# Reading the second feed-forward weight as float32 where it is used, in place of a bf16 copy made in an earlier stage

### What does this kernel compute?

```
xn = layernorm(x)                       # x: (2, 4096, 2048)
# attention branch
q, k, v = conv3(xn @ Wq.T), conv3(xn @ Wk.T), xn @ Wv.T
kv = k * v
y  = (irfft(rfft(kv) * rfft(ssm_kernel)) + kv * D_skip) * q
attn = y @ Wo.T + bo
# feed-forward branch
h = xn @ W1.T                           # W1: (8192, 2048)
a = gelu(clip(round(h / 0.1)) * 0.1)
ffn = a @ W2.T                          # W2: (2048, 8192)
out = x + attn + ffn
```

### Which lines change?

Phase 2b no longer copies W2: its two buffers, its semaphores and all 128 jobs go. In phase 5 each chunk is read straight from the float32 tensor w2T and cast to bf16 by the transfer. Since the cast is done on GpSimd's queue, odd chunks move there from the sync queue. Chunk size, buffers, matmuls and their order stay.

```diff
@@ _phase2b
-    gWC = [bld.dsem(f"p2bgWC{i}", "gpsimd") for i in range(2)]
-    xWC = [bld.dsem(f"p2bxWC{i}", "sync") for i in range(2)]
...
-        wcb = [sb(f"p2b_wc{i}", (128, 1024)) for i in range(2)]
-
-        CW2 = min(1024, D)
-        w2jobs = [(r, cc) for r in range(g.DFF // 128) for cc in range(D // CW2)]
-        w2state = {"n": 0, "val": {0: 0, 1: 0}}
-
-        def emit_w2(n):
-            for _ in range(n):
-                if not w2jobs:
-                    return
-                r, cc = w2jobs.pop(0)
-                wpar = len(w2jobs) % 2
-                if w2state["n"] >= 2:
-                    bld.wait(rec, "gpsimd", xWC[wpar], w2state["val"][wpar])
-                v = bld.dma(rec, "gpsimd", gWC[wpar], wcb[wpar][:, :CW2],
-                            env["w2T"][r * 128:(r + 1) * 128,
-                                       cc * CW2:(cc + 1) * CW2])
-                bld.wait(rec, "sync", gWC[wpar], v)
-                bld.dma(rec, "sync", xWC[wpar],
-                        env["w2_bf"][r * 128:(r + 1) * 128,
-                                     cc * CW2:(cc + 1) * CW2],
-                        wcb[wpar][:, :CW2])
-                w2state["val"][wpar] = bld.c[xWC[wpar]]
-                w2state["n"] += 1
...
-            emit_w2(2)
-        emit_w2(len(w2jobs))
@@ _phase5
-    gW2 = [bld.dsem(f"p5gW2{i}", ("gpsimd", "sync")[i % 2]) for i in range(2)]
+    gW2 = [bld.dsem(f"p5gW2{i}", "gpsimd") for i in range(2)]
...
                 par = fc % 2
-                weng = ("gpsimd", "sync")[par % 2]
                 if fc >= 2:
-                    bld.wait(rec, weng, "T", w2_tok[(eo, fc - 2)])
+                    bld.wait(rec, "gpsimd", "T", w2_tok[(eo, fc - 2)])
                 elif eo >= 1:
-                    bld.wait(rec, weng, "T", w2_tok[(eo - 1, FCH - 2 + fc)])
-                v = bld.dma(rec, weng, gW2[par], w2c[par][:, :],
-                            env["w2_bf"][fc * 128:(fc + 1) * 128,
-                                         eo * EOSZ:(eo + 1) * EOSZ])
+                    bld.wait(rec, "gpsimd", "T", w2_tok[(eo - 1, FCH - 2 + fc)])
+                v = bld.dma(rec, "gpsimd", gW2[par], w2c[par][:, :],
+                            env["w2T"][fc * 128:(fc + 1) * 128,
+                                       eo * EOSZ:(eo + 1) * EOSZ])
                 bld.wait(rec, "tensor", gW2[par], v)
```

### What does the profiler show before the change?

One profiled execution on the slowest core, in us unless ns is written; L12 is line 12 of the kernel. 1 busy time (PEld: TensorE's weight loads), 2 busy tenths in 40 slices (PEclk: granted clock), 3 DMA queues, 4 the chain that ended last, 5 costly groups with the idle time before them and its releaser, 6 DMA issues. The chain is left out here.

```text
span 5857.3 us, 52815 instructions; the slowest of 8 cores (5796.8 to 5857.3 us)
## 1 busy us (share of the span) xinstructions
PE 3417.8 (58%) x18322; PEld 1795.0 (31%) x18560; DVE 1402.5 (24%) x2784; ACT 413.6 (7%) x791; POOL 652.7 (11%) x1212
## 2 busy tenths in 40 slices
PE   3777732999972500065674774753276666656555
PEld 1333312888861200022232331321032222222222
DVE  0111130445441300002203113030017777310111
ACT  0111100222210100000000000000011111000000
POOL 0000010111110011111212112111000000011111
PEclk9899966999986855598897997976589999989888
DMA  8778778122117566678596785945131111121222
GB/s 173 191 186 191 177 198 126 30 37 45 30 16 105 112 130 129 138 206 202 145 224 161 184 216 137 215 140 118 27 77 47 51 51 47 44 76 53 72 76 74
DMA packets 426306, 681.64 MB, mean 116 GB/s; under 512 B 233024, under 2 KB 270912, under 8 KB 396480
## 3 DMA queue, kind: packets, MB, share of 16 engines
q0 software_dynamic: 120032, 437.42, 35.7%
q1 hardware_dynamic: 306016, 240.83, 14.2%
HBM read 612.46 MB, written 172.49 MB: 134 GB/s over the span
## 5 line engine op out<-in xcount | busy, mean ns | idle before, releaser
L835 PE MATMUL ps<-p_kvg,p_tf 128*128 128x512 bf16 x3199 | 756.7, 393 | 754.4 <-DMA p_kvg<-kv_sp 512.5
L360 PE MATMUL ps<-p_ssm,p_tf 128*128 128x512 bf16 x2133 | 524.5, 407 | 275.7 <-ACT p_kb L377 181.9
L835 PEld LDWEIGHTS ps<-p_kvg,p_tf 128*128 128x128 bf16 x3264 | 320.2, 100 | 1190.5 <-issue 854.7
L1124 PE MATMUL ps<-p_w,p_a 128*128 128x512 bf16 x2007 | 471.2, 385 | 306.4 <-DMA p_w<-w_bf 202.5
L1067 PE MATMUL ps<-p_xn,p_w 128*128 128x512 bf16 x2007 | 463.2, 381 | 252.4 <-DVE p_u L1081 217.4
L533 PE MATMUL ps<-p_xq,p_wk 128*128 128x256 bf16 x3328 | 367.6, 274 | 185.8 <-DMA p_xq<-xn_sp 185.8
L360 PEld LDWEIGHTS ps<-p_ssm,p_tf 128*128 128x128 bf16 x2176 | 221.3, 103 | 578.3 <-issue 362.3
L533 PEld LDWEIGHTS ps<-p_xq,p_wk 128*128 128x128 bf16 x3328 | 326.7, 98 | 225.0 <-issue 186.3
L1124 PEld LDWEIGHTS ps<-p_w,p_a 128*128 128x128 bf16 x2048 | 193.0, 98 | 584.6 <-issue 379.7
L533 PE MATMUL ps<-p_xq,p_wv 128*128 128x256 bf16 x3328 | 365.4, 273 | 0.0
L1067 PEld LDWEIGHTS ps<-p_xn,p_w 128*128 128x128 bf16 x2048 | 192.2, 98 | 523.5 <-issue 313.2
(11 more groups left out here) (80 smaller groups left out, 2317.4 us busy)
## 6 DMA issues: line engine op xcount, KB each, us to landing
p_tf<-tblf_sp POOLq DMA_DIRECT2D x136, 1024.0 KB, 7.5
tblf_sp<-p_tf SPq DMA_DIRECT2D x34, 1024.0 KB, 14.0
p_ti<-tbli_sp POOLq DMA_DIRECT2D x136, 256.0 KB, 3.0
p2b_wc<-w2T POOLq DMA_DIRECT2D x128, 256.0 KB, 5.0
w_bf<-p2b_wc SPq DMA_DIRECT2D x128, 256.0 KB, 2.3
p_wc<-w_lay POOLq DMA_DIRECT2D x128, 256.0 KB, 7.7
w_bf<-p_wc SPq DMA_DIRECT2D x128, 256.0 KB, 5.9
p_x<-x_slab POOLq DMA_DIRECT2D x26, 1024.0 KB, 11.0
```

The costliest lines, as they stand in the source:

```text
L360: return E.matmul(bank(b)[:, :GSZ], tf[par][:, sc * 128:(sc + 1) * 128], ssm_sb[:, sc * D + gg * GSZ:sc * D + gg * GSZ + GSZ], start=(sc = ...
L835: return E.matmul(bank(b)[:, :GSZ], tf[par][:, pc * 128:(pc + 1) * 128], kvg[kp3][:, pc * GSZ:(pc + 1) * GSZ], start=(pc == g.PC0), stop=( ...
L1124: return E.matmul(bank(tc)[:, :EOSZ], a[:, fc * NOWN + tc * 128: fc * NOWN + tc * 128 + 128], w2c[par][:, :], start=(fc == 0), stop=(fc == ...
```

### How long did it take before?

| | |
|---|---|
| time, median of 3 runs | 5858.94 us (5843.17 to 5866.13) |
| the profiled execution's own time | 5858.83 us |
| its span, slowest core | 5857.3 us (cores 5796.8 to 5857.3) |
| TensorE matmul busy | 3417.8 us (58%) |
| GpSimd busy | 652.7 us (11%) |
| mean granted clock of TensorE, by core | 0.845 to 0.851 |
| read from and written to DRAM | 612.46 MB, 172.49 MB |

### What was predicted before the run?

The prediction took the kernel, where the change acts first, to be bound by the copy of W2 to bf16 alone: 5859 - 413 + 90 = about 5536 us, with a range of 5460 to 5620 us 8 times in 10.

### What happened to the run time?

The kernel now needs 5.0% less time.

The changed kernel takes 5573.96 us (median of 10 runs) against 5856.72 us: the ratio is 0.9501, with a 95% interval of 0.9482 to 0.9521, so 4.8% to 5.2% less time, or some 292 us (5856.72 x 0.0499). Forecast were 5536 us and a range of 5460 to 5620. In some executions of either kernel the four cores of one half of the chip, or all eight, show a lower granted clock and the time is some per cent longer; the ratio leaves these out, so it is not quite that of the two medians.

A forecast was written before the change was run, and what follows sets the result against it.

The forecast's parts named there:

- The gain: End of phase 2b: without the W2 copy, 128 query transposes on the sync queue set the end; some 413 us go.
- The price: Second feed-forward matmul: one exposed load wait in each of 128 pairs grows 0.7 us, costing 90 us.
- The 3.3 us: Second feed-forward matmul: estimated landing time of a cast W2 chunk, 0.7 us above the bf16 chunk's 2.6 us.
- The route to a slower kernel: Second feed-forward matmul: cast loads do not overlap, 5.0 us each; 604 us more, about 6050 us; chance of slower 0.03.

### Why was the prediction right, and which term was too small?

**The gain.** The step was that with the copy gone, the transposes of the queries set the end of the query stage, and some 413 us vanish. That held: from the last query matmul to the first matmul of the next stage it took 508.4 us before and 104.1 after in the mean of 8 cores, 404 us less. On core 2 the last transpose starts at 2031.4 us and the next stage's first transfer at 2034.15. TensorE, VectorE and ScalarE had been idle while the copy went on alone (no busy time on any of them from 2066 to 2452 us on core 2), and the stages between phase 2b and the second feed-forward matmul took 2533 us before and 2527 after, so nothing came back of that gain. With the copy left out and the second feed-forward matmul fed with bf16 as before, that matmul took what it had taken (738.9 to 767.1 us on cores 0 to 3, 750.3 to 781.4 before), and with bf16 chunks all on GpSimd's queue the whole kernel took 0.930 of its time, some 410 us less.

This is the main cause of the measured 0.9501: 404 us that the copy of W2 had added behind the last query matmul are gone, and 127 us of them are paid in phase 5, where the second matmul went from 766.7 to 894.0 us.

**The price.** The step was 128 x 0.7 us = 90 us: in each pair of chunks (16 matmuls) one exposed wait, longer by what the load gets longer, with the second chunk's load in the shadow of the first. The latency was as estimated: the cast chunk lands in 3.3 us, against 2.6 us for the bf16 chunk. The loads overlap too: with bf16 chunks both on GpSimd's queue the matmul took 760.3 us against 766.7 with two queues. And the waits for chunks grew by almost the forecast sum, from 190.7 to 276.8 us in the mean of the six cores whose records are complete, 86 us. The 3.3 us had been chosen between loads of other sizes, so that it hit this closely was in part luck. And the waits did not keep their form: the second chunk is often not in the shadow, and TensorE waits 212 times for chunks in place of 131.

The term that was too small is this price, 90 us forecast and 127 measured (129 on these six cores), because it was taken to be waiting alone. The same 2048 matmuls were busy 478.8 us before and 519.5 after, 41 us more, and this has two parts. Some 14 us come from the pairs that a second wait splits: two bursts of 8 matmuls are busy 1.89 us each and one of 16 only 3.61. The other 27 us are the lower clock. The forecast priced a matmul at its upper clock, whatever the gap in front of it. But the granted clock in the first column block of core 2 went from 0.98 to 0.94, and the trace has pairs of 5.30 us beside pairs of 3.61, with weight loads 0.43 us apart, the lower of the two clock levels. Such matmuls stand in 26 of 124 pairs per core, in place of 7. Of 249 bursts (runs of matmuls without a wait) behind a wait of 1.9 us or more 113 hold some, of 1021 behind a shorter one 1; before the change only 37 bursts had so long a wait. The Trainium skill describes this in "TensorE: Matmul & The Clock Gate", under "HAM oscillation — how this bites in real kernels": a wait for a DMA can throttle the clock, and the next tile's matmuls then start at the lower level. The trace agrees, though here waits of about 2 us come before it, shorter than the 3 to 5 us of that page's kernel, and it strikes some of the bursts and not each.

**What makes the cast load longer.** The forecast drew 3.3 us from loads of other sizes. Bf16 loads of 256 KB landed in 2.9 us and gave a matmul of 823.1 us; bf16 loads of 128 KB landed in 2.5 us and gave 760.3. The remaining 71 us to 894.0 come with the float32 source and its cast, which no run separates. The Trainium skill gives, in "DMA: Bandwidth & Descriptors" under "Anatomy of one DMA — SWDGE (gpsimd) path", a fixed 2.0 us and bytes at 436 GB/s, which makes 2.3 and 2.6 us of the two sizes, an estimate from that page; the bf16 loads stand at 2.5 and 2.9, near it, and the cast load at 3.3, which is 0.7 above the estimate for the 256 KB that it reads.

**The route to a slower kernel.** It was that two cast loads do not overlap on one queue and a pair costs 10 us or more. It did not come: from the start of a pair to that of the next it takes 6.26 us in the mean of the six cores, and 2 pairs of 744 take over 10. With four chunk buffers in place of two the same cast loads kept TensorE supplied: 7.9 us of waits for chunks on core 2 in place of 285.1, a second matmul of 566.7 us and 5209.6 us in all. So the 127 us were not the queue's throughput, but the latency that two buffers cannot cover, and the lower clock behind the longer waits.

**What stays open.** Which part of a cast transfer takes the 0.4 us beyond a bf16 load of 256 KB was not tried, nor whether it is the cast or the float32 tensor that it reads. Nor is it shown why the clock falls in front of some pairs and not of others with as long a wait.

### What carries over to other kernels?

A copy that runs alone at the end of a stage costs its whole length; its replacement, a conversion at the place of use, costs only the latency that the buffers there leave exposed. Look at that wait first: where one load is exposed in each pair, every tenth of a microsecond more is paid as often as there are pairs, and a third and fourth small buffer can be worth more than the change itself (here the second matmul went from 894.0 to 566.7 us, 327 us less). And price a longer TensorE gap twice, as the wait and as the matmuls behind it that may run at the lower clock (here 86 and 27 us).

### What was not expected of the hardware?

Waits of about 2 us before 8 or 16 matmuls were often followed by matmuls at the lower clock, and shorter waits hardly ever (113 of 249 bursts behind a wait of 1.9 us or more, and 1 of 1021 behind a shorter one): 27 us of matmul time in a stage of 894 us. A cast load of 256 KB float32 landed 0.4 us later than a bf16 load of the same bytes read (3.3 against 2.9 us), though it writes half as much.
